# Local attention: one projection of the values per block of 128 tokens, kept in two buffers

### What does this kernel compute?

```python
bk, bv = (look_around(bk), look_around(bv))          # window w sees windows w-1 and w
sim = jnp.einsum('bhwid,bhwjd->bhwij', bq, bk)
mask = (i < j) | (i > j + WINDOW) | (j == -1)
sim = jnp.where(mask, -jnp.finfo(sim.dtype).max, sim)
attn = jax.nn.softmax(sim, axis=-1)
out = jnp.einsum('bhwij,bhwjd->bhwid', attn, bv)
```

### What was edited?

The values of a block are projected once, from its own 128 tokens, and not once per query window. The second window of the block uses them as they lie (`V[..., 1, ...]`). The first window needs the second half of the block before and the first half of this block: these are copied into `V[..., 0, ...]` with the halves exchanged, this block's first half to rows 0 to 63, its second half to rows 64 to 127 of the next block's buffer (the last block of a batch row has no next). The key columns for the first window are read in exchanged halves too, and the mask is built to match. The values are handled in every second step only, with three copies on ScalarE in place of one in every step. `V` has four block buffers in place of three.

```diff
-NBV = 3
+NBV = 4
...
+        half_masks = mask[:].rearrange("p a (i r) (x s) -> p a i r x s", i=2, x=2)
...
+                pool.wait_ge(made2, 7)
+                pool.memset(V[WIN:P, 0, 0, :, 0:HD], 0.0).then_inc(made2, 1)
                 for r in range(2):
...
+                    for x in range(2):
+                        for half in range(2):
+                            pool.wait_ge(made2, 8 + 4 * r + 2 * x + half)
+                            m = half_masks[half * WIN:(half + 1) * WIN, :, :, r, x].rearrange("p a i s -> p (a i) s")
+                            sign = 1 if r != x else -1
+                            pool.affine_select(out=m, in_=m, compare_op=ALU.is_ge, fill=MASKED, base=0,
+                                               pattern=[[0, 4], [sign, WIN]], channel_multiplier=-sign).then_inc(made2, 1)
...
-                def values(v):
-                    blk, r = v // 2, v % 2
-                    if v >= 1:
-                        pe.wait_ge(v_cp, v)
-                    lo = blk % NB * P + r * WIN
+                def values(blk):
+                    if blk >= 1:
+                        pe.wait_ge(v_cp, blk)
+                    lo = WIN + blk % NB * P
                     pe.matmul(ps[:, 1], hT[:, lo:lo + P], wv[:], start=True, stop=True).then_inc(v_mm, 1)
...
+                            keys = kT[:, 2 * (g % 2) + i, lo:lo + P]
+                            if r == 0:
+                                keys = keys.rearrange("p (x s) -> p x s", x=2)[:, ::-1]
...
-                        if 0 <= w + TURN_QK < NW:
-                            values(n0 + w + TURN_QK)
+                        if 0 <= w + TURN_QK < NW and (w + TURN_QK) % 2 == 0:
+                            values((n0 + w + TURN_QK) // 2)
...
-                def keep_values(v):
-                    blk, r = v // 2, v % 2
-                    act.wait_ge(v_mm, v + 1)
-                    if blk >= NBV:
-                        act.wait_ge(pv_mm, 2 * (blk - NBV) + 2)
-                    act.activation(V[:, blk % NBV, r, :, 0:HD], ps[:, 1].rearrange("p (h d) -> p h d", h=8), ACT.Copy).then_inc(v_cp, 1)
+                def keep_values(blk):
+                    act.wait_ge(v_mm, blk + 1)
+                    if blk >= NBV - 1:
+                        act.wait_ge(pv_mm, 2 * (blk - NBV + 1) + 2)
+                    made_values = ps[:, 1].rearrange("p (h d) -> p h d", h=8)
+                    act.activation(V[:, blk % NBV, 1, :, 0:HD], made_values, ACT.Copy)
+                    last = act.activation(V[0:WIN, blk % NBV, 0, :, 0:HD], made_values[0:WIN], ACT.Copy)
+                    if blk % NB < NB - 1:
+                        last = act.activation(V[WIN:P, (blk + 1) % NBV, 0, :, 0:HD], made_values[WIN:P], ACT.Copy)
+                    last.then_inc(v_cp, 1)
...
-                        if 0 <= w + TURN_QK < NW:
-                            keep_values(n0 + w + TURN_QK)
+                        if 0 <= w + TURN_QK < NW and (w + TURN_QK) % 2 == 0:
+                            keep_values((n0 + w + TURN_QK) // 2)
...
-                        dve.wait_ge(v_mm, min(2 * (blk - NB) + 3, (blk // NB) * NU))
+                        dve.wait_ge(v_mm, blk - NB + 1)
```

More of the change, by code:

```diff
@@ L574, in _ @@
                                    pattern=[[-1, P]], channel_multiplier=1).then_inc(made2, 1)
+                pool.wait_ge(made2, 7)
+                pool.memset(V[WIN:P, 0, 0, :, 0:HD], 0.0).then_inc(made2, 1)
                 for r in range(2):
[L576 to L586, removed]
+                    for x in range(2):
[5 more added lines that the diff above has]
+                                               pattern=[[0, 4], [sign, WIN]], channel_multiplier=-sign).then_inc(made2, 1)
+                pool.wait_ge(made2, 16)
                 def add(s):
@@ L610, in _ @@
                 pe.wait_ge(made, NMADE)
-                pe.wait_ge(made2, 11)
+                pe.wait_ge(made2, 16)
                 pe.wait_ge(made_v, 2)
@@ L648, in scores @@
                             lo = u * P + r * WIN
+                            keys = kT[:, 2 * (g % 2) + i, lo:lo + P]
+                            if r == 0:
+                                keys = keys.rearrange("p (x s) -> p x s", x=2)[:, ::-1]
                             pe.matmul(ps[:, 4 + g % 2, (2 * i + r) * P:(2 * i + r + 1) * P], qbd[:, blk % 2, 2 * (g % 2) + i, r],
-                                      kT[:, 2 * (g % 2) + i, lo:lo + P], start=(i == 0 and r == 0), stop=False, skip_group_check=True)
+                                      keys, start=(i == 0 and r == 0), stop=False, skip_group_check=True)
                     pe.matmul(ps[:, 4 + g % 2], identb[:], mask[:, 0 if u == 0 else 1].rearrange("p a s -> p (a s)"),
@@ L666, in weigh @@
                         pe.wait_ge(on_v, g)
-                    pe.wait_ge(v_cp, 2 * blk + 2)
+                    pe.wait_ge(v_cp, blk + 1)
                     for i in range(2):
@@ L765, in _ @@
                 act.wait_ge(made, NMADE)
-                act.wait_ge(made2, 11)
+                act.wait_ge(made2, 16)
                 act.wait_ge(made_v, 2)
@@ L882, in _ @@
                 dve.memset(qbd[:], 0.0).then_inc(made_v, 1)
-                dve.wait_ge(made2, 11)
-                dve.memset(mask[:, 0].rearrange("p (i r) s -> p i r s", i=2)[:, :, 0, 0:WIN], MASKED).then_inc(made_v, 1)
+                dve.wait_ge(made2, 16)
+                dve.memset(half_masks[:, 0, :, 0, 1], MASKED).then_inc(made_v, 1)
                 dve.wait_ge(made, NMADE)
```

### Where does the old version spend its time?

One profiled execution on the slowest core, in us unless ns is written; L12 is line 12 of the kernel. 1 busy time (PEld: TensorE's weight loads), 2 busy tenths in 40 slices (PEclk: granted clock), 3 DMA queues, 4 the chain that ended last, 5 costly groups with the idle time before them and its releaser, 6 DMA issues. The chain is left out here.

```text
span 3387.3 us, 40246 instructions
## 1 busy us (share of the span) xinstructions
PE 2650.3 (78%) x11792; PEld 1107.1 (33%) x11792; DVE 2312.7 (68%) x3190; ACT 1804.7 (53%) x3138; POOL 669.5 (20%) x469
## 2 busy tenths in 40 slices
PE   5566746659999879999876888788878887888786
PEld 1122212216656436656331223222222232223332
DVE  3999399947766347766347785878587858785254
ACT  5333533336666336566435675567556755675353
POOL 1566045633333024333020000000000000000111
PEclk8879878979999989999886999799979997999898
DMA  1111011100000000000001001100110011000100
GB/s 58 56 65 54 27 44 68 62 33 1 1 1 1 27 6 1 1 1 1 1 21 61 2 2 36 47 2 2 36 48 2 2 38 46 2 2 19 44 12 12
DMA packets 24997, 80.01 MB, mean 24 GB/s; under 512 B 5108, under 2 KB 6240, under 8 KB 22176
## 3 DMA queue, kind: packets, MB, share of 16 engines
q1 hardware_dynamic: 24208, 75.34, 6.2%
q10 hardware_dynamic: 576, 2.10, 0.2%
HBM read 64.71 MB, written 12.71 MB: 23 GB/s over the span
## 5 line engine op out<-in xcount | busy, mean ns | idle before, releaser
L1436 ACT ACTIVATE d_PT<-d_ps 128x512 f32<-128x512 f32 x1024 | 562.7, 595 | 295.6 <-PE d_ps L1272 291.1
L1500 DVE TENSOR_REDUCE d_mx<-d_ps 128x1 f32<-128x1024 f32 x512 | 599.4, 1218 | 126.4 <-PE d_ps L1251 126.2
L1251 PE MATMUL d_ps<-d_KS,d_QS 96*128 96x512 bf16 x1024 | 354.6, 435 | 78.3 <-DVE d_mx L1500 53.9
L181 PE MATMUL m_ps<-m_hC,m_ident 128*128 128x512 f32 x512 | 291.2, 698 | 147.5 <-POOL m_hC L172 139.7
L1272 PE MATMUL d_ps<-d_QS,d_KS 128*128 128x512 bf16 x1024 | 358.6, 394 | 56.1 <-ACT d_PT L1436 43.7
L172 POOL TENSOR_TENSOR m_hC<-m_hs,m_Cs 128x1024 f32<-128x1024 f32 x128 | 301.4, 2355 | 372.7 <-DVE m_hs L410 371.3
L313 ACT ACTIVATE m_ps<-m_dt,m_neg_a 128x512 f32<-128x512 f32 x256 | 176.9, 692 | 331.8 <-DVE m_hs L410 325.3
L1281 PE MATMUL d_ps<-d_PT,d_Vd 128*32 128x512 f32 x2048 | 279.7, 620 | 11.8 <-ACT d_craw L1431 9.0
L1791 POOL MEMSET f_mean_w<- 128x128 f32 x1 | 0.2, 210 | 1371.9 <-POOLq L1135 1371.9
L590 POOL TENSOR_TENSOR l_t<-l_t 128x512 f32<-128x512 f32 x128 | 162.5, 1270 | 410.2 <-DVE l_t L911 410.2
L623 PE MATMUL l_ps<-l_wqk,l_hT 128*128 128x512 f32 x256 | 148.1, 662 | 96.1 <-DVE l_hT L895 87.6
(11 more groups left out here) (312 smaller groups left out, 4478.2 us busy)
## 6 DMA issues: line engine op xcount, KB each, us to landing
m_Cs<-m_scratch_c SPq DMA_DIRECT2D x64, 512.0 KB, 3.6
d_KS<-d_scratch_qk SPq DMA_DIRECT2D x16, 576.0 KB
d_QS<-d_scratch_qk SPq DMA_DIRECT2D x48, 192.0 KB
d_scratch_qk<-d_PT SPq DMA_DIRECT2D x30, 256.0 KB, 3.0
xT<-in_xT SPq DMA_DIRECT2D x4, 512.0 KB, 3.3
l_tab<-in_l_tables SPq DMA_DIRECT2D x2, 1024.0 KB, 4.7
summed<-d_PT ACTq DMA_DIRECT2D x4, 512.0 KB, 8.0
f_s_in<-summed SPq DMA_DIRECT2D x4, 512.0 KB, 4.0
```

The costliest lines, as they stand in the source:

```text
L181: mm = pe.matmul(out[:, c * HALF:(c + 1) * HALF], lhsT, rhs(c), start=start, stop=stop)
L1251: mm = pe.matmul(ps[:, 2 + 2 * (k % 2) + c], QS[0:KQ, h, i * P:(i + 1) * P], KS[0:KQ, h, c * HALF:(c + 1) * HALF], start=True, stop=True)
L1436: act.activation(PT[:, n % 2, h4, c * HALF:(c + 1) * HALF], ps[:, e % 2], ACT.Exp).then_inc(exp_a, 1)
L1500: dve.tensor_reduce(mx[:, k:k + 1], banks(2 + 2 * (k % 2)), AX_X, ALU.max).then_inc(max_v, 1)
```

### How long did it take before?

| | before |
|---|---|
| time, median of 3 runs | 3389.45 us (3389.4 to 3391.95) |
| time of the profiled execution | 3389.18 us |
| its span | 3387.3 us |
| granted TensorE clock, mean over the span | 0.904 |
| busy over the span: TensorE, VectorE, ScalarE | 78%, 68%, 53% |
| first and last projection of the values (both layers) | 754.0 and 1610.4 us |
| in the stretch 800 to 900 us: TensorE, VectorE, ScalarE busy | 92.10, 70.47, 61.16 us |
| granted TensorE clock in that stretch | 1.00 |

### What was expected?

The prediction took the VectorE-ScalarE loop as the bound, not TensorE. 56 x 0.9 + 8 x 0.3 = 53 us, less some 5 in first blocks, gave 3436 us, 8 times in 10 between 3412 and 3452.

### Faster or slower?

New time over old: 1.0273, so slower.

The changed kernel takes 3480.22 us (median of 4 runs, 3478.01 to 3484.46), the kernel before 3389.43 us beside it (4 runs): ratio 1.0273, 95% interval 1.0258 to 1.0289. It is slower by 91 us; the forecast was 47 us slower, in a range that ends at 3452 us.

The account below looks back on a forecast made before the run.

Parts of the forecast that it names:

- The loop between VectorE and ScalarE sets the pace: Attention steps: VectorE's rotation to subtraction, then ScalarE's exponential, copies and square bound the kernel; TensorE's 1.12 us projection is outside.
- Three copies in place of one add 1.20 us to one step; the other gains 0.3: ScalarE ahead of the square: 0.60 us copy becomes three, other step loses its copy; the block grows by 0.9 us.
- The sum of this is 47 us: Whole kernel: 56 x 0.9 + 8 x 0.3 = 53 us, less some 5; predicted 3436 us.
- The 5 us that the first blocks of each layer were to give back: First blocks of each layer, before there are scores: some 5 us given back from the 53 us.
- TensorE just waits longer: Step losing projection and copy: next q/k projection already waits 0.43 us for VectorE's shifted tokens, so the removal saves nothing.

### Why was the prediction right in direction and wrong in size?

The 91 us have two causes, of similar size when they are added in this order: first ScalarE's copies, three in place of one in every second step of the loop, then TensorE's clock, which falls when the projection is gone. In the attention, from the first to the last rotation of each layer, the kernel needs 714.44 us before and 806.27 us after. With one product of the projection's size put back per block of 128 tokens, which nobody reads, so that TensorE does as much as before, it needs 764.59 us, and all 102 steps looked at run on the full clock (a step is the time between the starts of two successive rotations). So the copies cost 50.2 us and the lost clock 41.7 us more. The buffers and the mask cost nothing that shows: with only the two copies of half the partitions moved one step later in the changed kernel, its steps on the full clock took 5.29 and 5.43 us, where the kernel before took 5.29 and 5.68.

- *The loop between VectorE and ScalarE sets the pace, TensorE does not.* Right as long as the clock is full. With nothing but the 64 projections removed from the kernel before, the steps were 5.29 and 5.68 us, as before, wherever the clock was 1.00.
- *Three copies in place of one add 1.20 us to one step; the other gains 0.3.* Right. At a clock of 1.00 the steps went from 5.29 to 6.50 (+1.21) and from 5.68 to 5.43 us (-0.25). The copies of 64 partitions took 0.58 and 0.59 us, the one of 128 partitions 0.60.
- *The sum of this is 47 us.* Right for the copies: the kernel with the copies and TensorE's work as before took 3434.43 us against 3386.07, 48 us more. In part that is luck, as small terms were off in both directions. The 5 us that the first blocks of each layer were to give back had no row behind them; with the product put back the first four steps of each layer were as long as before, which at 0.9 us per block makes some 4 us. And the steps with the output projection were not set apart; they grew by 0.92 us and not by 1.20.
- *In the step that loses the projection "TensorE just waits longer".* This step failed. The forecast priced the wait at nothing and kept all of TensorE's passes at the durations of the full clock. In the changed kernel 63 of 102 steps had a granted clock below 1.00. In the step read closely, the engine came back from a wait of 2.00 us, its clock was 0.50 from 889 to 892 us, and the scores took 1.92 us in place of 1.06. Then VectorE's maximum waited 0.48 us for the scores and ScalarE's copy 1.97 us for the turned queries: TensorE was in the loop for that step. The 39 steps that kept the full clock took what the same kind of step took with the product put back, 6.50 and 5.43 us for the two main kinds; below it these took 7.14 and 5.81 us on average.

The two losses feed each other. In the attention the removal alone cost 12.8 us and the copies alone 50.2 us, 63.0 together; the change cost 91.8. The copies lengthen the block and the removal empties it: the clock was below 1.00 in no step with the copies alone, in 25 of 102 with the removal alone, and in 63 with both. These are single profiled executions. Why one wait is followed by a fall and another of the same length is not stays open.

The Trainium skill, page "TensorE: Matmul & The Clock Gate", section "What's actually happening", says that a gate ahead of the array passes all or part of the clock's pulses, and that it follows how busy the engine has been. The trace agrees: windows of one microsecond show 1.00 and, after the wait, 0.50.

### What carries over to other kernels?

Work taken off an engine that is not in the loop gained nothing here, and on TensorE it cost 12.8 us by itself: before removing a matrix product, look at the granted clock of the stretch and at how long the engine will wait after. For a kernel in lockstep, follow the loop step by step: the distance between two starts of the same instruction, beside the clock of each step, splits a loss into its parts. Work moved to an engine inside the loop belongs where that engine waits: with the two copies of half the partitions one step later, where ScalarE waits for VectorE, the changed kernel took 3392.61 us in place of 3480.22.

### What did the runs show of the hardware?

- TensorE's clock went with its waits, which come once in a block of 11 to 13 us. The longest wait of the projection of queries or keys for its tokens, in a stretch of 270 us, was 0.9 us before and 1.2 us with one product per block put back into the changed kernel, and the clock stayed at 1.00. It was 1.8 us with the projections removed from the kernel before, and 25 of 102 steps were below 1.00; it was 1.8 us too with the changed kernel's copies of half the partitions moved one step later, and 19 were. In the changed kernel it was 2.1 us, and 63 were. A single wait doesn't decide: one of 2.08 us in the changed kernel passed without a fall.
- A product that nobody reads can be cheaper than none: with 64 of them, 1.12 us each, the changed kernel took 3434.43 us in place of 3480.22 (48 us above the kernel before in place of 91), and with twice as many it was no better (3434.21 us).
- On ScalarE a copy of 64 partitions takes as long as one of 128: 0.58 to 0.59 us against 0.60 for 512 elements per partition. The Trainium skill, page "ScalarE: Activation LUTs", section "What ACT_TABLE_LOAD costs", puts the ACTIVATE instruction at one element per cycle and lane. These rows agree: 512 elements per partition cost the same on 64 partitions as on 128.
